# A recommendation tower in fp32: the last table's bank, the order of the transposes, and what TensorE runs behind the last dots

### What does this kernel compute?

```python
e = jnp.stack([tbl_0[ids[:, 0]], ..., tbl_26[ids[:, 26]]], axis=1)   # 512 x 27 x 128
dot = jnp.einsum('bnd,bmd->bnm', e, e)
z = dot.reshape(512, 27 * 27)[:, idx]          # the 351 pairs i < j
h = jnp.concatenate([z, dense_ctx], axis=1)    # 512 x 367
h = jnp.maximum(h @ W_top1 + b_top1, 0.0)      # 367 -> 512
h = jnp.maximum(h @ W_top2 + b_top2, 0.0)      # 512 -> 256
y = h @ W_top3                                 # 256 -> 1
```

### Which lines change?

The last small table's look-up leaves the ring of three banks and goes into hid[1], a bank of the first layer that is free at that time; it has a semaphore of its own, which the dots of block 2 and the second half of block 0's first layer await. In TensorE's order, transposes of gathered rows move to earlier places: (1,3) ahead of the first quarter of dots, (2,0) one quarter earlier, (3,1) and (3,2) ahead of the z transpose and the first layer of block 2. The second half of block 2's second layer goes from the middle of the last block's dots to behind them. Two products of 128 x 128 by 512 columns whose result nobody reads follow it, and a third stands behind the z transposes and block 2's third layer. ScalarE and VectorE do their copies in an order that fits.

```diff
--- before.py
+++ after.py
@@ -65,11 +65,12 @@
 LAST = NS - 1
 
 EMB_USES = ([use for t in range(LAST) for use in ([BEFORE[t]] if t in BEFORE else []) + [t]]
-            + [(1, 3), (2, 0), LAST, (2, 1), "z0", (2, 2), "z1", (2, 3), (3, 0), "z2", (3, 1), (3, 2), (3, 3), "z3"])
+            + [(1, 3), (2, 0), (2, 1), "z0", (2, 2), "z1", (2, 3), (3, 0), (3, 1), "z2", (3, 2), (3, 3), "z3"])
 DVE_COPIES = [(2, NG - 1), (3, NG - 1)]
 USE = {what: n for n, what in enumerate(EMB_USES)}
 
-BLOCK_USES = [USE[LAST - 1] + 1, USE[1, NG - 1] + 1] + [max(USE[c, NG - 1], USE[LAST]) + 1 for c in (2, 3)]
+BLOCK_USES = [USE[LAST - 1] + 1] + [USE[c, NG - 1] + 1 for c in range(1, BLOCKS)]
+FILL = 2, 1
 
 ND = NF - 1
 FOLDS = ND // 2
@@ -142,6 +143,9 @@
             return (et[:, c * P:(c + 1) * P, slots[0]:slots[-1] + 1],
                     emb[USE[c, g] % EBANKS][:, 0:len(slots) * P].rearrange("p (q b) -> p b q", b=P))
 
+        def look_up_bank(t):
+            return hid[1][:, 0, :] if t == LAST else emb[USE[t] % EBANKS][:, :]
+
         def uses_copied(engine, uses):
 
             by_dve = sum(what in DVE_COPIES for what in EMB_USES[:uses])
@@ -166,6 +170,7 @@
         hot_made, act_hot_made, runs_used = sem("hot_made"), sem("act_hot_made"), sem("runs_used")
         squared, warmed = sem("squared"), sem("warmed")
         emb_full, emb_copied, emb_copied_dve = sem("emb_full"), sem("emb_copied"), sem("emb_copied_dve")
+        last_copied = sem("last_copied")
         gathered = [[sem(f"gathered{c}_{g}") for g in range(NG)] for c in range(BLOCKS)]
         gram_full, dots_made = sem("gram_full"), sem("dots_made")
         folded, z_made = sem("folded"), sem("z_made")
@@ -232,7 +237,8 @@
 
             def copy_small(t):
                 act.wait_ge(runs_used, RUNS_DONE[t])
-                nc.scalar.activation(et[:, COLS[t], SLOT[t]], emb[USE[t] % EBANKS][:, 0:WIDTH[t]], ACT.Copy).then_inc(emb_copied, 1)
+                nc.scalar.activation(et[:, COLS[t], SLOT[t]], look_up_bank(t), ACT.Copy
+                                     ).then_inc(last_copied if t == LAST else emb_copied, 1)
 
             def copy_group(c, g):
                 act.wait_ge(emb_full, c * NG + g + 1)
@@ -303,11 +309,11 @@
             fold_first(2)
             copy_group(3, 0)
             copy_group(3, 1)
+            copy_group(3, 2)
             relu_1(2, 0)
-            copy_group(3, 2)
             relu_1(2, 1)
+            fold_first(3)
             relu_2(2)
-            fold_first(3)
             relu_1(3, 0)
             relu_1(3, 1)
             relu_2(3)
@@ -387,10 +393,10 @@
             copy_y(1)
             copy_zt(2)
             copy_last_group(3)
+            make_z(3)
             relu_2_high(2)
-            make_z(3)
+            copy_zt(3)
             copy_y(2)
-            copy_zt(3)
             relu_2_high(3)
             copy_y(3)
 
@@ -398,8 +404,8 @@
         def _(pe):
             def look_up_run(t, run):
                 a, b = RUNS[t][run]
-                bank = emb[USE[t] % EBANKS][:, 0:WIDTH[t]]
-                if run == 0 and USE[t] >= EBANKS:
+                bank = look_up_bank(t)
+                if run == 0 and t < LAST and USE[t] >= EBANKS:
                     uses_copied(pe, USE[t] - EBANKS + 1)
                 pe.wait_ge(hi_made, HI_OF[t][a])
                 for ch in range(a, b):
@@ -431,6 +437,8 @@
             def some_dots(c, quarter):
                 if quarter == 0:
                     uses_copied(pe, BLOCK_USES[c])
+                    if c == BLOCKS // 2:
+                        pe.wait_ge(last_copied, 1)
                     if c:
                         pe.wait_ge(dots_made, 2 * c)
                 for g in range(quarter * LANES // 4, (quarter + 1) * LANES // 4):
@@ -455,6 +463,8 @@
                 last.then_inc(zt_full, 1)
 
             def layer_1(c, half):
+                if c == 0 and half == 1:
+                    pe.wait_ge(last_copied, 1)
                 if c:
                     pe.wait_ge(h1_made, 2 * (c - 1) + half + 1)
                     if half == 0:
@@ -486,6 +496,11 @@
                                             start=(k == 0), stop=(k == H2 // P - 1))
                 last.then_inc(y_full, 1)
 
+            def keep_busy(times):
+                for _ in range(times):
+                    nc.tensor.matmul(emb[(USE["z3"] + 1) % EBANKS][:, :], hi[:, 0, 0:D], hot[:, 0, :],
+                                     start=True, stop=True)
+
             pe.wait_ge(consts, 2)
             for t in range(LAST):
                 if t in BEFORE:
@@ -495,12 +510,12 @@
 
             pe.wait_ge(gram_cleared, 1)
             look_up_run(LAST, 0)
+            transpose_group(1, 3)
             some_dots(0, 0)
             look_up_run(LAST, 1)
             some_dots(0, 1)
-            transpose_group(1, 3)
+            transpose_group(2, 0)
             some_dots(0, 2)
-            transpose_group(2, 0)
             some_dots(0, 3)
             look_up_run(LAST, 2)
             transpose_group(2, 1)
@@ -519,8 +534,8 @@
             transpose_group(2, 2)
             transpose_z(1)
             transpose_group(2, 3)
+            layer_3(0)
             layer_1(1, 0)
-            layer_3(0)
             some_dots(2, 0)
             layer_1(1, 1)
             some_dots(2, 1)
@@ -530,20 +545,20 @@
             some_dots(2, 3)
             layer_3(1)
             transpose_group(3, 0)
+            transpose_group(3, 1)
             transpose_z(2)
-            transpose_group(3, 1)
+            transpose_group(3, 2)
             layer_1(2, 0)
-            transpose_group(3, 2)
             layer_1(2, 1)
             transpose_group(3, 3)
             layer_2(2, 0)
-            some_dots(3, 0)
-            some_dots(3, 1)
+            for quarter in range(4):
+                some_dots(3, quarter)
             layer_2(2, 1)
-            some_dots(3, 2)
-            some_dots(3, 3)
+            keep_busy(FILL[0])
+            transpose_z(3)
             layer_3(2)
-            transpose_z(3)
+            keep_busy(FILL[1])
             layer_1(3, 0)
             layer_1(3, 1)
             layer_2(3, 0)
```

### What does the profiler show before the change?

The page is one execution under the profiler, slowest core; times in us unless marked ns, Lnnn a source line. Parts: engine busy times, 40 slices in busy tenths (PEclk is TensorE's granted clock), DMA queues, the critical chain, the costliest instruction groups (busy, mean ns, idle before and its releaser), DMA issues.

```text
span 113.8 us, 3491 instructions
## 1 busy us (share of the span) xinstructions
PE 96.5 (85%) x1482; PEld 80.8 (71%) x1482; DVE 64.6 (57%) x169; ACT 63.7 (56%) x102; POOL 72.0 (63%) x74
## 2 busy tenths in 40 slices
PE   0089999999999989999959689899998699557992
PEld 0057787687688867868749569798987499446992
DVE  3199999999999799999960052055002601162001
ACT  5097999999989999977740440243221552110230
POOL 6778877887778877877777777767776720000000
PEclk9999999999999999999999999999999999995579
DMA  1788779997778987210122112111211110000000
GB/s 36 230 249 327 258 242 363 329 372 256 118 276 152 255 294 251 95 46 23 46 59 62 52 52 71 50 52 46 75 50 48 46 52 6 0 6 0 0 6 4
DMA packets 7920, 14.09 MB, mean 124 GB/s; under 512 B 2688, under 2 KB 4992, under 8 KB 7904
## 3 DMA queue, kind: packets, MB, share of 16 engines
q1 hardware_dynamic: 5920, 9.80, 27.0%
q0 software_dynamic: 1984, 4.07, 12.5%
HBM read 13.85 MB, written 0.00 MB: 122 GB/s over the span
## 4 chain that ended last, share of the span: by engine, by line
PE 63%; DVE 14%; issue 9%; ACT 8%; DMA 4%; SPq 1%; DVEq 0%; ACTq 0%
PE emb L411 13%; PE hid L467 13%; PE emb L416 13%; PE gram L439 11%; DVE hot L332 6%; PE tail L477 4%; DMA raw<-in_small 4%; DVE lo L326 3%; PE hid L477 3%; PE emb L427 3%; ACT hi L230 2%; DVE dots L357 2%; ACT et L235 2%; PE emb L453 2%; ACT hot L258 2%
## 5 line engine op out<-in xcount | busy, mean ns | idle before, releaser
L219 POOL DMA_INDIRECT got<-in_tbl,idx x62 | 70.1, 1131 | 18.8 <-issue 18.8
L332 DVE TENSOR_SCALAR hot<-sids,rowid 128x512 fp32r<-128x512 int16 (+1 forms) x86 | 37.3, 469 | 3.4 <-DMA sids<-in_small_ids 3.4
L411 PE MATMUL emb<-hot,hi 128*128 128x512 f32 (+1 forms) x104 | 30.7, 409 | 8.4 <-ACT hi L230 6.2
L411 PEld LDWEIGHTS emb<-hot,hi 128*128 128x128 f32 x104 | 18.9, 195 | 14.8 <-issue 7.9
L416 PE MATMUL emb<-hot,lo 128*128 128x512 f32 (+1 forms) x104 | 28.3, 390 | 0.0
L416 PEld LDWEIGHTS emb<-hot,lo 128*128 128x128 f32 x104 | 19.6, 194 | 3.9
L326 DVE TENSOR_TENSOR lo<-raw,hi 128x256 fp32r<-128x256 f32 x52 | 21.1, 415 | 1.7 <-ACT hi L230 1.6
L230 ACT ACTIVATE hi<-raw 128x1024 fp32r<-128x1024 f32 (+3 forms) x14 | 14.4, 1032 | 4.4 <-DMA raw<-in_small 4.4
L467 PE MATMUL hid<-zt,w1s 128*128 128x128 f32 (+1 forms) x96 | 15.1, 317 | 1.4 <-DVE zt L370 1.1
L439 PE MATMUL gram<-et 128*26 128x26 f32 x1024 | 13.3, 191 | 3.2 <-issue 2.6
L235 ACT ACTIVATE et<-emb 128x512 f32<-128x512 f32 (+1 forms) x12 | 14.1, 1175 | 2.6 <-PE emb L416 2.4
(11 more groups left out here) (27 smaller groups left out, 40.7 us busy)
## 6 DMA issues: line engine op xcount, KB each, us to landing
raw<-in_small SPq DMA_DIRECT2D x7, 512.0 KB, 6.0
raw<-in_small SPq DMA_DIRECT2D x4, 640.0 KB, 5.9
sids<-in_small_ids SPq DMA_DIRECT2D x12, 128.0 KB, 4.6
got<-in_tbl,idx POOLq DMA_INDIRECT x62, 4.4
w1s<-in_w SPq DMA_DIRECT2D x1, 768.0 KB, 7.3
w2s<-in_w SPq DMA_DIRECT2D x1, 512.0 KB, 8.5
raw<-in_small SPq DMA_DIRECT2D x2, 128.0 KB, 3.9
raw<-in_small SPq DMA_DIRECT2D x1, 256.0 KB, 4.1
```

The source lines that it names most:

```text
L219: pool.indirect_dma_start(got[:, c, q, :], None, tables[ORDER[q]][:, :], bass.IndirectOffsetOnAxis(idx[:, c, ORDER[q]:ORDER[q] + 1], 0)).t ...
L332: nc.vector.tensor_scalar(hot[:, n % HOTS, 0:WIDTH[t]], sids[:, t % RAWS, COLS[t]], rowid[:, KINDS.index(CHUNKS[t]), ch:ch + 1], None, ALU ...
L411: nc.tensor.matmul(bank, hi[:, t % SPLITS, ch * D:(ch + 1) * D], hot[:, (DONE[t] - CHUNKS[t] + ch) % HOTS, 0:WIDTH[t]], start=(ch == 0), s ...
```

### What were the times without the change?

| what | value |
|---|---|
| time, median of 3 runs | 116.62 us (115.63 to 117.62) |
| the profiled execution's own time | 115.58 us |
| its span in the profile | 113.8 us |
| TensorE busy | 96.5 us, 85% of the span |
| VectorE, ScalarE, GpSimd busy | 64.6, 63.7 and 72.0 us |
| TensorE on the chain that ended last | 63% of the span |
| last gather's instruction on GpSimd | 90.65 to 91.60 us |
| idle TensorE amid the last block's dots | 1.20 us from 98.11 us on, put down to "issue" |
| idle TensorE ahead of the last z transposes | 1.38 us, ended by VectorE's z |
| idle TensorE ahead of the last first layer | 0.61 us, ended by VectorE's copy of zt |
| granted TensorE clock | 1.00 up to 102 us, 0.50 from 103 to 109 us, 1.00 at the end |

### Faster or slower?

Change in run time: -3.8%.

The changed kernel took 112.84 us (median of 4 executions, 111.66 to 115.09) where the kernel before took 116.19 us. The ratio is 0.962 (interval 0.956 to 0.968). In a second set it took 112.72 us (median of 7) beside 116.64 us, a ratio of 0.954 (0.947 to 0.961). The ratios leave out executions far above a kernel's fastest, which for the changed kernel are mostly those in which the granted clock fell somewhere; the medians hold all of them, and their own ratios are 0.971 and 0.966.

The account below looks back on a forecast made before the run. TensorE's program order was taken as the path, with the gathers and the final VectorE and ScalarE chain as bounds; 0.9 + 1.1 + 2.6 - 0.1 = 4.5 us gave 112.1, a possible clock fall 112.5 us, range 110.8 to 115.0.

Parts of the forecast that it names:

- the main cause: Last block's first layer, behind the last dots: filling the wait for z keeps the clock up, 2.6 us gained.
- The way to a slower kernel: Gather wait and stalling dots lower the clock before the dots and through the tail: 118 us; chance of slower 0.03.
- The step that failed: Last block's dots: block 2's second-layer half leaves them for the wait for z, 1.1 us gained, stall staying.
- The mis-sized term: Ahead of the last dots: own bank for the last table and (3,1) moved into a wait, 0.9 us counted.
- My cap: At (3,3): last gathered bytes land at about 93.0 us, so gains ahead of it beyond 0.9 us become waiting.
- The smallest term: Behind the last z transposes: third layer and last idle product overrun the wait for zt, about 0.1 us lost.

### Why the prediction came out, and which of its steps did not

The forecast was 112.5 us, 4.1 below the 116.62 measured until then, and the changed kernel took 112.84 us, or 112.72 in a second set. The time and the main cause were right; one term of the sum was wrong and another was mis-sized, and that these two nearly cancel is luck.

**The main cause: TensorE's clock behind the last dots.** I forecast that work placed in the wait for the last z would hold the granted clock at 1.00 (2.4 GHz), worth 2.6 us. Right: in the profile before, the clock was 0.50 (1.2 GHz) from 102.5 to 109.3 us, after stretches of 1.20 and 1.38 us in which TensorE idled; a third, of 0.61 us, follows the fall. In the profile after it was 1.00 throughout, and the 24 products of the last first layer took 2.85 us in place of 5.46; with the second layer that is 2.8 of the 3.9 us by which the spans differ. The way to a slower kernel that I had named, a clock that falls ahead of the last dots and stays low through them, stands in none of the eight profiles: the clock is 1.00 from the last dots' start to their end in each. The TensorE page of the Trainium skill (TensorE: Matmul & The Clock Gate, Part 1: The HAM clock gate) gives half and full rate as the two levels of that gate; the traces agree, with 0.50 and 1.00 as the levels of every stretch between two changes.

**What holds it.** I had counted the moved half of a second layer and the idle products (whose result nobody reads) together. Either can do it, the half here always with the third layer moved behind the last z transposes. Without the products the changed kernel took 111.24 us, with a mean clock of 1.00 in three executions of four. With the half and the third layer moved in the kernel before, and nothing else of the change but the order of copies at the end, it was 1.00 in three of six and the time then 113.2 to 114.5 us; with the products alone, in two of four and 113.0 us. The front of the change (the last table's bank and the transposes moved forward) alone gave 115.32 us and never 1.00. The products do not always hold it: with the half put back amid the dots, the profiled execution idled 1.25 us behind the dots and the clock fell there. Whether the half ever fails is open: in the one profile of a kernel with the half behind the dots in which the clock fell, it fell in the middle and held at the end. Over all executions whose mean clock is known, kernels with some filling behind the last dots had a mean of 1.00 in 14 executions of 29, kernels with none in 0 of 23 (19 of them the kernel before). The half without products had it in 6 of 10, half and products together in 5 of 11, so nothing shows that the products add to what the half does. The mean also drops for a fall in the middle, so these counts do not tell how often the end itself held. The idle ahead of the last z transposes goes with it in the profiles: 1.38, 1.37 and 1.25 us where the clock fell, 0.35 to 0.82 where it held.

**The step that failed: 1.1 us from taking the second layer's half out of the dots.** I took the stall amid the dots to stay as long as it was. It grew from 1.20 to 2.32 us, by about what the half had filled, and the dots ended only 0.1 us sooner after their start (4.89 us in place of 5.01), so the term was worth 0.1 us in place of 1.1. Put back amid the dots, the half shrank the stall to 1.04 us and the span from the dots' start to the stall's end was 3.88 us, against 4.00 with the half behind the dots. In all eight traces the stall begins after 178 products, counted from the first dot and with those of the half where it stands amid them, and no semaphore is awaited there. What TensorE waits for stays open. A transfer of 16 KB on the queue named "instruction" falls between 95.50 and 95.75 us in the profile after, before TensorE stops at 95.99 us, and TensorE goes on at 98.31 us. In each of the eight traces such a transfer falls 1.2 to 1.5 us behind the first dot, and TensorE goes on 2.4 to 2.8 us behind it; what passes in between no trace shows. The runtime page of the Trainium skill (Runtime: NRT & Kernel Launch, Instruction fetch mechanics) has the stream refilled in blocks of 16 KiB and a crossing "mostly hidden". The profile agrees on the block, 12 packets with 0.20 MB. Whether a crossing is hidden here is not shown: if the stall is one, it costs up to 2.3 us among products as short as these.

**The mis-sized term: 0.9 us from the front.** I counted 1.3 us for the last table's bank and 0.4 for moved transposes, and capped them at 0.9 by the last gather, ahead of (3,3), the transposes of the last block's last group. Between the profiles before and after, the last dots start 0.97 us earlier, but that is a coincidence: the products right ahead of the last table started 0.71 us later in the profile after (57.09 in place of 56.38). Against the run with only the half and the third layer moved, in which those products start at 57.09 too, the front is worth 1.77 us at the last dots and 1.5 us of span (111.4 to 109.9); against the same run the changed kernel without idle products, which differs from it by the front alone, gains 1.81 and 2.0 us. Each is one pair of profiles. The wait of 1.32 us ahead of the last table is in that run and gone in the changed kernel. My cap did not bind in the profile after, where the last gathered bytes had landed by 92.0 us in place of about 93: (3,3) waited for nothing, and (3,2) waited 0.28 us. It did bind in a second profiled execution of the changed kernel: there GpSimd's gathers ran later, the last one landed at 94.93 us, (3,3) started on it at 94.97, and the last dots started at 96.34, later than the 95.28 of the kernel before. What the bank and the moved transposes give apart was not tried.

**The smallest term.** I took off 0.1 us for the third layer and the last idle product, which were to overrun the wait for the copy of z. They did not: the last first layer starts 1.15 us behind the z transposes with the product and 1.16 without it.

**What I left out: the price of the front.** In that second profiled execution of the changed kernel, GpSimd's gathers ran about 2.4 us later than in the first, and the transposes of block 2's first two groups, (2,0) and (2,1), waited 0.78 and 2.17 us for them; the clock then fell to 0.50 from 69 to 72 us, and the execution took 113.58 us where the fastest took 110.61. In the run with the front alone, falls at 66 and 90 us, behind a stall of 1.72 us and behind waits of 0.75 and 0.54, left a ratio of 0.997 (0.989 to 1.005), with medians of 115.32 and, for the kernel before, 116.89 us. That stall, amid the first block's dots, is 0.61 to 1.16 us in the three traces without the front and between none and 1.73 us in the five with it, so that the front lengthens it is not shown. With the clock at 1.00 throughout, the kernels with front and filling took 110.61 to 112.72 us, the middle of nine being 111.25. The changed kernel alone has a middle of 111.66 us in its five such executions, and 112.72 us over all eleven: in the other six, of 111.71 to 115.09 us, the clock fell somewhere.

### What carries over to other kernels?

Where a chain of other engines ends a kernel and TensorE's last large stage stands behind it, look at the granted clock of that stage: here useful work moved from inside a stage into the wait behind it let that last stage take 2.92 us in place of 5.46, in executions in which the clock then held, without any work being taken away, and idle products were not needed beside it. Before counting what is moved out of a run of very short products as a gain, see whether a stall inside the run ends at a fixed time after the run's start; then the stall takes the place of what was moved. Work moved ahead of gathers turns part of its gain into waits whose length varies between executions, so judge such a change by several of them.

### What did the runs show of the hardware?

A fall of the clock is not settled by the program alone: one kernel, the second layer's half behind the last dots without the front and the products, ran at a mean of 1.00 in three executions (113.2 to 114.5 us) and at 0.955 or 0.97 in three (114.8 to 116.8 us). TensorE can stop for 0.9 to 2.3 us amid a block's 256 products of 26 columns with no semaphore to wait for: in the last block it stopped after 178 products in each of the eight traces, and started again 3.6 to 4.0 us behind the first of them.
